# Behind attention: four tiles of x loaded in advance, the residual sum formed in place, GpSimd outside the barrier, fewer weight casts

## What was changed

GpSimd no longer takes part in the barrier, and waits for the other four engines before it goes on. Four tiles of x (before: two) are loaded during the last head, and each next load is issued ahead of the store of x2. ScalarE writes the normalised product into the buffer of x2, VectorE adds x there in place, and the wait for the store out of that buffer moves from VectorE to ScalarE. Chunks 0 and 1 are issued matrix by matrix between the tiles instead of at once. 33 chunks are cast in advance instead of 35: three cast matrices instead of six are issued in the stage behind attention, and three instead of six behind the first gathers; two more chunks are loaded in float32 and cast on the way.

```diff
@@ -148,8 +148,7 @@
 
     nc.sbuf_base = base_mark
     s_woT = sb("s_woT", [128, 2 * H * 1024], BF16)
-    s_xr = [sb(f"s_xr{i}", [128, D], F32) for i in range(2)]
-    s_ao = [sb(f"s_ao{i}", [128, D], F32) for i in range(2)]
+    s_xr = [sb(f"s_xr{i}", [128, D], F32) for i in range(4)]
     s_x2 = [sb(f"s_x2{i}", [128, D], F32) for i in range(3)]
     s_x2n = [sb(f"s_x2n{i}", [128, D], BF16) for i in range(3)]
     s_x2nT = sb("s_x2nT", [128, ND * 512], BF16)
@@ -248,7 +247,7 @@
     rms_v, rms_s, otil_v, tr_t, tr_v = sem("rms_v"), sem("rms_s"), sem("otil_v"), sem("tr_t"), sem("tr_v")
     stage = sem("stage")
 
-    xr_in = [sem(f"xr_in{i}") for i in range(2)]
+    xr_in = [sem(f"xr_in{i}") for i in range(4)]
     x2_out = [sem(f"x2_out{i}") for i in range(3)]
     x2n_out = [sem(f"x2n_out{i}") for i in range(3)]
     proj_t, st1_v, rs1_s, ao_s = sem("proj_t"), sem("st1_v"), sem("rs1_s"), sem("ao_s")
@@ -280,7 +279,7 @@
 
     def stage_end(eng, n):
         eng.drain().then_inc(stage, 1)
-        eng.wait_ge(stage, 5 * n)
+        eng.wait_ge(stage, 4 * n)
 
     xre = x_dram.ap().rearrange("(n p) f -> n p f", p=128)
 
@@ -731,7 +730,8 @@
 
 
 
-    NCAST = 35
+    NCAST = 33
+    CAST_ATTN = 12 * H - 3
     CAST = [RING + ((k + 1) * (E * NDC - RING) - 1) // NCAST for k in range(NCAST)]
 
     def cast_matrix(g, u):
@@ -781,20 +781,21 @@
 
 
     def load_xr(y, n):
-        y.dma_start(s_xr[n % 2][:], xre[n]).then_inc(xr_in[n % 2], 16)
+        y.dma_start(s_xr[n % 4][:], xre[n]).then_inc(xr_in[n % 4], 16)
 
     def residual_sync(y):
 
         y.wait_ge(qk_t, 16 * H)
-        load_xr(y, 0)
-        load_xr(y, 1)
+        y.wait_ge(vg_t, 16 * H)
+        for n in range(4):
+            load_xr(y, n)
 
     def proj_sync(y):
         for s in range(NT):
             y.wait_ge(x2_v, s + 1)
+            if s + 4 < NT:
+                load_xr(y, s + 4)
             y.dma_start(sc_x2.ap()[s * 128:(s + 1) * 128, :], s_x2[s % 3][:]).then_inc(x2_out[s % 3], 16)
-            if s + 2 < NT:
-                load_xr(y, s + 2)
             y.wait_ge(x2n_s, s + 1)
             y.dma_start(sc_x2n.ap()[s * 128:(s + 1) * 128, :], s_x2n[s % 3][:]).then_inc(x2n_out[s % 3], 16)
 
@@ -840,12 +841,11 @@
                 v.wait_ge(proj_t, 2 * s + 2)
                 stats(v, pao[s % 2][0][:], pao[s % 2][1][:], s_st[0][s % 2], st1_v)
                 v.wait_ge(ao_s, s + 1)
-                v.wait_ge(xr_in[s % 2], 16 * (s // 2 + 1))
-                if s >= 3:
-                    v.wait_ge(x2_out[s % 3], 16 * (s // 3))
+                v.wait_ge(xr_in[s % 4], 16 * (s // 4 + 1))
+                v.tensor_add(s_x2[s % 3][:], s_x2[s % 3][:], s_xr[s % 4][:]).then_inc(x2_v, 1)
+                v.drain()
+                if s >= 2:
                     v.wait_ge(x2n_s, s - 1)
-                v.tensor_add(s_x2[s % 3][:], s_ao[s % 2][:], s_xr[s % 2][:]).then_inc(x2_v, 1)
-                v.drain()
                 stats(v, s_x2[s % 3][:, 0:512], s_x2[s % 3][:, 512:1024], s_st[1][s % 2], st2_v)
             if s >= 6 and s % 4 == 2:
                 q = (s - 6) // 4
@@ -856,12 +856,13 @@
         for k in range(NT + 3):
             if k < NT:
                 s.wait_ge(st1_v, k + 1)
-                if k >= 2:
-                    s.wait_ge(x2_v, k - 1)
+
+                if k >= 3:
+                    s.wait_ge(x2_out[k % 3], 16 * (k // 3))
                 st = s_st[0][k % 2]
                 rstd(s, st)
                 for dc in range(2):
-                    ins = s.activation(s_ao[k % 2][:, dc * 512:(dc + 1) * 512], pao[k % 2][dc][:], AF.Identity,
+                    ins = s.activation(s_x2[k % 3][:, dc * 512:(dc + 1) * 512], pao[k % 2][dc][:], AF.Identity,
                                        bias=st[:, 6:7], scale=st[:, 5:6])
                 ins.then_inc(ao_s, 1)
             n = k - 2
@@ -1043,12 +1044,21 @@
 
     NCH = E * NDC
 
+    def load_w1(g, c):
+        g.dma_start(s_w1c[c % RING][:], w1.ap()[c]).then_inc(w1_in[c % RING], 16)
+
+    def load_w2(g, c):
+        g.dma_start(s_w2c[c % RING][:], w2.ap()[c]).then_inc(w2_in[c % RING], 16)
+
+    def load_w3(g, c):
+        g.dma_start(s_w3c[c % RING][:], w3.ap()[c]).then_inc(w3_in[c % RING], 16)
+
     def load_chunk(g, c):
         if c >= RING:
             g.wait_ge(y_t, c - RING + 1)
-        g.dma_start(s_w1c[c % RING][:], w1.ap()[c]).then_inc(w1_in[c % RING], 16)
-        g.dma_start(s_w2c[c % RING][:], w2.ap()[c]).then_inc(w2_in[c % RING], 16)
-        g.dma_start(s_w3c[c % RING][:], w3.ap()[c]).then_inc(w3_in[c % RING], 16)
+        load_w1(g, c)
+        load_w2(g, c)
+        load_w3(g, c)
 
     def ffn_sync(y):
         for n, c in enumerate(CAST):
@@ -1085,11 +1095,20 @@
     def ffn_pool(g):
 
 
-        load_chunk(g, 0)
-        load_chunk(g, 1)
-        for k in range(6):
-            g.wait_ge(x2_v, 2 * k + 2)
-            cast_matrix(g, 12 * H - 3 + k)
+
+        g.wait_ge(stage, 4)
+        u = CAST_ATTN
+        for c in range(2):
+            g.wait_ge(x2_v, 7 * c + 1)
+            load_w1(g, c)
+            g.wait_ge(x2_v, 7 * c + 2)
+            load_w2(g, c)
+            g.wait_ge(x2_v, 7 * c + 4)
+            load_w3(g, c)
+            g.wait_ge(x2_v, 7 * c + 6)
+            cast_matrix(g, u + c)
+        g.wait_ge(x2_v, NT - 1)
+        cast_matrix(g, u + 2)
         g.wait_ge(proj_t, 2 * NT)
         load_chunk(g, 3)
         load_chunk(g, 4)
@@ -1100,8 +1119,8 @@
             g.wait_ge(x2n_out[i], 16 * ((NT - i + 2) // 3))
         gather(g, 0)
         gather(g, 1)
-        for u in range(12 * H + 3, 3 * NCAST):
-            cast_matrix(g, u)
+        for k in range(u + 3, 3 * NCAST):
+            cast_matrix(g, k)
         for c in range(RING, NCH):
             if c % NDC == 2:
                 if c >= 10:
@@ -1337,7 +1356,6 @@
 
     def pool_program(g):
         attn_pool(g)
-        stage_end(g, 1)
         ffn_pool(g)
 
     def sync_program(y):
```

## The program it belongs to

```python
x = x + layernorm(attn(layernorm(x), ...))     # differential attention, 8 heads, output product with Wo
x = x + layernorm(ffn(layernorm(x), ...))      # 16 experts, each takes 256 of 2048 tokens

# ffn, for one batch item
probs = softmax((silu(h @ router_w1) @ router_w2).T)      # by expert, over the tokens
weights, idx = top_k(probs, 256); weights /= weights.sum(-1) + 1e-9
out[idx] += weights * ((silu(h[idx] @ w1) * (h[idx] @ w2)) @ w3)   # for each expert
```

## The kernel as it stood

| | before |
|---|---|
| time, median of 3 runs | 2536.09 us (2526.72 to 2618.79) |
| profiled execution, its own time | 2531.07 us |
| profiled execution, span of the slowest core | 2529.5 us |
| PE, DVE, ACT busy, share of the span | 80%, 38%, 33% |
| chain that ended last: PE, DMA, DVE | 59%, 19%, 7% |
| stage behind attention, by the chain | about 1207 to 1394 us |
| selection, by the chain | about 1394 to 1454 us |
| PE busy from 1267 to 1394 us | 88.98 of 127 us |
| DMA share from 1394 to 1470 us, 1570 to 1770 us | 0.50, 1.01 |

### Its profile

The page is one execution under the profiler, slowest core; times in us unless marked ns, Lnnn a source line. Parts: engine busy times, 40 slices in busy tenths (PEclk is TensorE's granted clock), DMA queues, the critical chain, the costliest instruction groups (busy, mean ns, idle before and its releaser), DMA issues.

```text
span 2529.5 us, 41571 instructions; the slowest of 8 cores (2505.3 to 2529.5 us)
## 1 busy us (share of the span) xinstructions
PE 2024.5 (80%) x15321; PEld 1447.8 (57%) x15321; DVE 957.1 (38%) x2430; ACT 833.9 (33%) x1107; POOL 212.6 (8%) x294
## 2 busy tenths in 40 slices
PE   4799999999999999988776176767878687678760
PEld 2367777777777777776332055545655465456540
DVE  3545454544444544533254632222222222122117
ACT  4245555554555455566255000000000000000005
POOL 0000000000000000010000021111111111111000
PEclk9899999999999999999888578988989899799885
DMA  6578685858585767699898689999999999999997
GB/s 165 162 92 106 101 109 101 109 101 109 101 109 101 106 96 117 109 125 110 154 221 182 109 102 215 238 225 233 227 236 234 227 232 228 221 237 224 240 254 273
DMA packets 65639, 419.94 MB, mean 166 GB/s; under 512 B 10210, under 2 KB 10756, under 8 KB 37508
## 3 DMA queue, kind: packets, MB, share of 16 engines
q0 software_dynamic: 30528, 243.55, 62.3%
q1 hardware_dynamic: 33552, 173.03, 21.0%
q10 hardware_dynamic: 1364, 0.70, 0.1%
HBM read 589.48 MB, written 156.24 MB: 295 GB/s over the span
## 4 chain that ended last, share of the span: by engine, by line
PE 59%; DMA 19%; DVE 7%; another core or an unknown queue 5%; issue 3%; ACT 3%; DVEq 2%; ACTq 1%; POOLq 1%; POOL 0%; SPq 0%
PE pA L620 18%; DMA s_w1c<-w 13%; PE pS L540 8%; PE pF L574 8%; PE pY L1194 6%; PE pG L1179 5%; PE pV L1179 5%; PE pF L586 4%; DMA s_w2c<-w 2%; DVEq L344 2%; DMA s_xr<-x 1%; PE pF L428 1%; DMA sc_w<-w 1%; DVE s_oh L1119 1%
## 5 line engine op out<-in xcount | busy, mean ns | idle before, releaser
L728 ACT ACTIVATE s_et<-pS,s_bias 128x1024 bf16<-128x1024 f32 x512 | 570.5, 1115 | 472.7 <-PE pS L540 471.0
L620 PE MATMUL pA<-s_v,s_et 128*128 128x257 bf16 x4096 | 547.6, 274 | 17.7 <-DVE s_oc L645 8.0
L620 PEld LDWEIGHTS pA<-s_v,s_et 128*128 128x128 bf16 x4096 | 389.1, 98 | 133.4 <-issue 60.7
L1231 ACT ACTIVATE s_gs<-pG 128x512 bf16<-128x512 f32 x128 | 76.5, 597 | 889.8 <-PE pG L1179 889.8
L1179 PE MATMUL pG<-s_xgT,s_w1c 128*128 128x256 bf16 x2048 | 257.5, 289 | 128.8 <-DMA s_w1c<-w 127.2
L540 PE MATMUL pS<-s_qt,s_kt 128*128 128x256 bf16 x2048 | 308.5, 273 | 0.5 <-ACT s_et L728 0.5
L1179 PEld LDWEIGHTS pG<-s_xgT,s_w1c 128*128 128x128 bf16 x2048 | 211.0, 104 | 167.6 <-issue 133.0
L1194 PE MATMUL pY<-s_w3c,s_hb 128*128 128x512 bf16 x1024 | 257.0, 409 | 34.6 <-DMA s_w3c<-w 34.6
L1263 DVE TENSOR_TENSOR s_hb<-pV,s_gs 128x512 bf16<-128x512 f32 x128 | 88.4, 690 | 482.2 <-PE pV L1179 481.5
L1179 PE MATMUL pV<-s_xgT,s_w2c 128*128 128x256 bf16 x2048 | 241.8, 278 | 28.2 <-DMA s_w2c<-w 28.1
L1179 PEld LDWEIGHTS pV<-s_xgT,s_w2c 128*128 128x128 bf16 x2048 | 203.4, 100 | 71.8 <-issue 34.9
(11 more groups left out here) (222 smaller groups left out, 1583.6 us busy)
## 6 DMA issues: line engine op xcount, KB each, us to landing
sc_w<-w POOLq DMA_DIRECT2D x105, 1024.0 KB, 12.3
s_w1c<-sc_w SPq DMA_DIRECT2D x35, 1024.0 KB, 22.2
s_w2c<-sc_w SPq DMA_DIRECT2D x35, 1024.0 KB, 29.7
s_w3c<-sc_w SPq DMA_DIRECT2D x35, 1024.0 KB, 38.2
s_w1c<-w POOLq DMA_DIRECT2D x29, 1024.0 KB, 49.8
s_w2c<-w POOLq DMA_DIRECT2D x29, 1024.0 KB, 58.1
s_w3c<-w POOLq DMA_DIRECT2D x29, 1024.0 KB, 66.7
s_xstage<-x SPq DMA_DIRECT2D x16, 512.0 KB, 5.3
```

The source lines that it names most:

```text
L620: ins = t.matmul(pA[qt][:, 0:257], s_et[q % 4][:, i * 256 + qt * 128: i * 256 + qt * 128 + 128], s_v[h % 2][:, kt * 257:(kt + 1) * 257], s ...
L728: s.activation(s_et[q % 4][:], pS[q % 2][:], AF.Exp, bias=s_bias[:, h % 2:h % 2 + 1], scale=SCALING).then_inc(exp_s, 1)
L1231: s.activation(s_gs[c % 2][:, k * 512:(k + 1) * 512], pG[k][:], AF.Silu).then_inc(silu_s, 1)
```

## On the chip

The kernel now needs 1.4% less time.

The kernel after took 2495.23 us (median of 4, 2494.68 to 2495.97), the kernel before 2533.23 us (median of 4, 2526.72 to 2618.79). The ratio is 0.9859, 95% interval 0.9835 to 0.9882: 1.4% faster. Executions in which some cores ran longer at a lower granted clock are left out of every ratio here, and without the one of 2618.79 us the kernel before has a median of 2530.36 us. The profiled execution has a span of 2494.4 us (2529.5 before) on its slowest core, which is core 4 (core 1 before).

A forecast was written before the change was run, and what follows sets the result against it. Bound behind attention by a VectorE-ScalarE relay, in the feed-forward stage by weight DMA. The stage behind attention gains 26 us, casts and float32 chunks cancel; 26 to 32 us off 2531 led to 2503 us, range 2480 to 2532.

The forecast's parts named there:

- The loads of x: Stage behind attention: 21.0 us of late x loads reach its end; four tiles and weights matrix by matrix remove nearly all.
- forming the sum in place: Stage behind attention: moves one wait from VectorE to ScalarE, costing nothing, as a store has three tiles' time to land.
- The casts and the float32 chunks: Feed-forward: three casts fewer behind the gathers save about 20 us; six matrices changing queue add about 21; they cancel.
- 6.5 us per megabyte: Software queue's DMA time per megabyte, from 62.3% of 2529.5 us over 243.55 MB; the hardware queue took 3.1.
- What fewer casts are worth in the whole time: Three casts fewer inside the stage behind attention may give a few microseconds more of undisturbed relay.
- The barrier: Before the product with Wo: without GpSimd, TensorE is freed earlier by its 4.8 us wait for GpSimd's queue.
- The way to slower: Feed-forward: TensorE waits out one 49.8 us landing for a now float32 chunk, giving 2553 us; slower by over 2%: 0.04.

## Review

### Why the prediction was right, and where its steps were not

The time was 2495.23 us where 2503 was predicted, inside 2480 to 2532; 1.4% faster. The direction and the size held; the account of which part earns it held only in part. Below, "the adds" are the time from the first to the last of the 16 additions of x in the stage behind attention, and "the gate products" the time from the first to the last product with w1 in the feed-forward stage, both as the mean of the eight cores.

**The main cause** is that in the stage behind attention GpSimd's queue carries fewer weight transfers and carries them spaced out, so that the small transfers of x and x2 land in time. The adds took 156.2 us before and 135.0 us after, and these 21.2 us are two thirds of the 31.8 us by which the mean core became faster. VectorE waited 27.1 us for loads of x before, on the slowest core from 1170 to 1300 us, and not at all after. Two parts of the change share this. With all of the change but the fewer casts, so with 35 chunks and six casts in the stage, the adds took 141.8 us: 14.4 us less than before. The three casts fewer give the other 6.8 us, and taken out of the stage of the kernel before, with nothing else changed there, they gave 9.4 us.

**The loads of x.** Forecast: 21.0 us, nearly all of it from four tiles in place and weights issued one matrix at a time, and "a few microseconds" more from fewer casts. The sum of the stage held, the shares did not: 14.4 and 6.8 us. Nor does either half of the first share earn anything alone. Four tiles and the sum in place alone gave a ratio of 1.0028 (0.9961 to 1.0096) and adds of 157.5 us. The weights matrix by matrix alone gave 1.0053 (1.0034 to 1.0072) and adds of 168.7 us, slower. The sentence that forming the sum in place "should cost nothing, as a store has three tiles' time to land" failed with the first of these: a store of x2 issued into the two chunks took 46.22 us, and ScalarE waited for it in place of VectorE's wait for x. With everything else changed, going back to two tiles of x lengthened the adds by only 1.4 us, to 136.4 us.

**The casts and the float32 chunks** were forecast to cancel: 20 us saved by three casts fewer, 21 us lost to six matrices on GpSimd's queue. Cancel they nearly did. With all parts in, the gate products took 5.2 us less; with the changed kernel brought back to 35 chunks they took 4.5 us more, but only 0.9 us more on the four cores where attention ended as usual. This was partly luck, as both prices were off. 6.5 us per megabyte is an average over the whole span. Three more casts behind the gathers, nine instead of six, cost 28.0 us, because GpSimd waits for earlier casts to land before it issues the next ones, and the load of the next chunk stands behind them: 62.1 us of such waits with nine, 31.6 us with six, none with three. With no cast there and the same two chunks more in float32, the gate products took 12.3 us less. The six float32 matrices then cost some 34 to 44 us and not 21. This is an estimate, from 28.0 us for the second three casts and 18.6 to 28.0 us for the first three, less the 12.3 us; the 18.6 us are the difference of two kernels with 33 chunks (970.8 and 952.2 us) run at different times.

**What fewer casts are worth in the whole time** was forecast at a few microseconds, and that term was too small; it is the step of the forecast that missed. Brought back to 35 chunks, the changed kernel took 2517.8 us instead of 2495.23, in runs made at another time. From the other side, 33 chunks alone took 2523.89 us where the kernel before beside it took 2548.91, a ratio of 0.9910 (0.9892 to 0.9928), but the kernel before took only 2529.95 and 2530.36 us at other times. So the part is worth from 6 to 25 us of a gain of some 35 us, and the two comparisons just given, 22.6 and 25 us, point to the upper end. Where it lies beyond the adds is shown only in part.

**The barrier.** Forecast 4.8 us; measured 4.1 us in the gap between attention and the first product with Wo, and at the first add. Put back into the changed kernel, GpSimd in the barrier cost 9.3 us at the first add. The term was right for the two kernels compared, but the barrier's price is not the same in both, and it is open why.

**The way to slower,** that TensorE waits out a whole landing for a chunk that is now float32, did not come. TensorE's waits for w1, w2 and w3 loads on the slowest core sum to 188.4 us (137.8 + 22.4 + 28.2) from 1365 to 2465 us, where they were 189.9 (127.2 + 28.1 + 34.6) from 1390 to 2500 before.

So the stage behind attention came out at 25.3 us (21.2 and 4.1) where 26 was forecast, with the shares inside it wrong, and the feed-forward stage gained a few microseconds where nothing was forecast. The open point is how the fewer casts' share and the spacing's share add up in runs made together. They may depend on each other: spacing lengthened the adds with six casts and two tiles, and with three casts and two tiles, next to the other parts, it did not.

### What to carry to other kernels

When a small transfer lands late, look at how many bytes another queue has in flight at that time. Moving the small load further ahead only helps if the store that frees its neighbour's buffer is not late for the same reason. Price background copies by what their issuer waits for and what stands behind them, and not only by the average rate of the span: here three copies were issued at once, and each further three held up the next load by about 31 us. A copy made ahead of time, in a stretch with full DMA engines, can cost more than it saves later. Try the parts of such a change one by one and in pairs, because one that helps beside another can be a loss alone.

### What was not expected of the hardware

- A 512 KB store of x2 took 46.22 us to land while GpSimd's queue moved two chunks, and 9.0 us in the median from 1180 to 1290 us of the changed kernel.
- The gap at the barrier with GpSimd in it was 5.0 and 4.2 us in the two profiles of the kernel before, and 10.6 and 8.9 us in the two kernels with GpSimd in the barrier and four tiles of x, which ran on another chip than the second of these profiles. The reason was not found.
- The kernel before took 2548.91 us in the median in one set of runs and 2529.95 us in a later one on the same chip, at the same granted clocks (0.905 to 0.914 and 0.906 to 0.917) and with all cores longer. The reason was not found.
